# Folding the down weights of a two-layer gated network in two f16 passes, on one core

### Which function is being tuned?

```python
def fwht(x):                       # normalised Walsh-Hadamard transform over the last dim
    ...
    return (x / jnp.sqrt(jnp.asarray(n, x.dtype))).reshape(orig_shape)

def _L0_ffn_ref(input, SU_ug, SU_dp, Wscale_ug, Wscale_dp, W_up, W_gate, W_down):
    ...
    x = fwht(x * SU_ug) / SCALE
    x_up = x @ W_up.T * (Wscale_ug[:INTER] * SCALE)
    x_gate = x @ W_gate.T * (Wscale_ug[INTER:] * SCALE)
    x = jax.nn.silu(x_gate) * x_up
    x = fwht(x * SU_dp) / SCALE
    x = x @ W_down.T * (Wscale_dp * SCALE)
    return x.reshape(input.shape)
...
x = x + 0.5 * _L0_ffn_ref(_layernorm(x), ...)
x = x + _L0_attn_ref(_layernorm(x), ...)      # two decayed scans along the row, and a bias
x = x + 0.5 * _L0_ffn_ref(_layernorm(x), ...)
```

### Which lines change?

The fold of the down weights is made of two f16 products (high half, low half) with an f16 copy of `had`, instead of one fp32 product. So the transposed weights are split in two halves: ScalarE writes the high one, scaled by `wsc`, and VectorE the low one (`wdT_lo`, new). The scale must be known before the first split, so the maximum over the partitions and its broadcast on PE come one chunk sooner, and VectorE's `feta_scales` is ahead of the first fold. `wdT_copy` goes ahead of `act_hi` on ScalarE; `wd_hi_down` of the parts 2 and 3 goes to VectorE. GpSimd makes `hadh`. VectorE's work for chunks 0 to 10 is written out in order.

```diff
@@ gpsimd
-
+            pool.wait_ge(had_ready, 1)
+            pool.tensor_scalar(hadh[:, :], had[:, :], 1.0, None, ALU.mult).then_inc(hadh_ready, 1)
             pool.wait_ge(mx_ready, 1)
@@ tensor, wd_folds(r)
                 pe.wait_ge(wdT_ready, r + 1)
+                pe.wait_ge(hadh_ready, 1)
                 ...
-                pe.matmul(HWD[r][:, :], had[:, :], wdT[:, r % 2, :], start=True, stop=True).then_inc(wd_fold, 1)
+                for h in (HI, LO):
+                    mm = pe.matmul(HWD[r][:, :], hadh[:, :], wdT_u[:, r % 2, h], start=(h == HI), stop=(h == LO))
+                mm.then_inc(wd_fold, 1)
@@ tensor, prepare(K)
+                if K == 4:
+                    mx_transpose()
                 if K == 5:
-                    mx_transpose()
-                if K == 6:
                     mx_broadcast()
@@ scalar, wdT_copy(r)
                 sc.wait_ge(wd_T, r + 1)
+                sc.wait_ge(wsc_ready, 1)
                 if r >= 2:
                     sc.wait_ge(wd_fold, r - 1)
-                sc.copy(wdT[:, r % 2, :], TWD[r][:, :]).then_inc(wdT_ready, 1)
+                sc.activation(wdT_u[:, r % 2, HI], TWD[r][:, :], ACT.Copy, scale=wsc[:, 0:1]).then_inc(wdT_hi, 1)
@@ scalar, prepare(K), behind act_hi(K, K)
                 if 7 <= K < 10:
                     wd_hi(K - 7)
-                if 6 <= K < 10:
-                    wdT_copy(K - 6)
-                if 7 <= K < 11:
+                if 7 <= K < 9:
                     wd_hi_down(K - 7)
@@ scalar, the loop over K, ahead of act_hi(K, K)
+                if 6 <= K < 10:
+                    wdT_copy(K - 6)
@@ vector
+            def wdT_lo(r):
+                dve.wait_ge(wdT_hi, r + 1)
+                dve.scalar_tensor_tensor(wdT_u[:, r % 2, LO], TWD[r][:, :], wsc[:, 0:1], wdT_u[:, r % 2, HI],
+                                         ALU.mult, ALU.subtract).then_inc(wdT_ready, 1)
+
+            def wd_hi_down(r):
+                dve.wait_ge(wdhi_ready, 2 * r + 2)
+                dve.tensor_scalar(wdn[:, r:NC:4, HI_DN, :], wdn[:, r:NC:4, HI, :], 1.0 / LO_UP, None, ALU.mult)\
+                   .then_inc(wd_dn_ready, 1)
@@ vector, the order of chunks 2 to 10 (before: evict_up(K), act_lo(K-1, K-1), prepare(K))
+            w_lo(2)
+            evict_up(3)
+            act_lo(2, 2)
+            dve.wait_ge(wd_sq, 2)
+            dve.tensor_reduce(mx[:, 1:2], wdss[:, :], AX_X, ALU.max).then_inc(mx_ready, 1)
+            w_lo(3)
+            mx_over_partitions()
+            evict_up(4)
+            act_lo(3, 3)
+            mx_copy()
+            split_hi(1)
+            evict_up(5)
+            split_lo(1)
+            feta_scales()
+            wdT_lo(0)
+            act_lo(4, 4)
+            evict_up(6)
+            act_lo(5, 5)
+            dve.wait_ge(feta_ready, 1)
+            for r in range(2):
+                evict_up(7 + r)
+                act_lo(6 + r, 6 + r)
+                wdT_lo(1 + r)
+                wd_lo(r)
+            evict_up(9)
+            wdT_lo(3)
+            wd_lo(2)
+            wd_hi_down(2)
+            act_lo(8, 8)
+            evict_up(10)
+            wd_lo(3)
+            wd_hi_down(3)
+            act_lo(9, 9)
```

More of the change, by code:

```diff
@@ L37 @@
 NORM_MIN = 1e-18
+WDT_TOP = 2.0 ** 13
 XS = 2.0 ** 10
@@ L148, in macaron_kernel @@
         silx = sb("silx", [P, SLOT])
+        hadh = silx[:, 0:P // 2].bitcast(F16)
+        wdc, wdi, wsc, fw = (silx[:, P + i:P + i + 1] for i in range(4))
         xs0 = sb("xs0", [P, 5, 2, SLOT], F16)
@@ L283, in macaron_kernel @@
         had_ready = sem("had_ready")
+        hadh_ready = sem("hadh_ready")
         ident_ready = sem("ident_ready")
@@ L307, in macaron_kernel @@
         wd_T = sem("wd_T")
+        wsc_ready = sem("wsc_ready")
+        wdT_hi = sem("wdT_hi")
         wdT_ready = sem("wdT_ready")
@@ L1293, in _, with mx_over_partitions, mx_copy, feta_scales @@
             dve.tensor_reduce(mx[:, 0:1], fch[:, :], AX_X, ALU.max, apply_absolute_value=True).then_inc(mx_ready, 1)
-            def feta_scales():
+            def mx_over_partitions():
+                dve.wait_ge(mx_T, 1)
+                chained(dve.tensor_reduce(m2[:, :], T[0][0:2, 0:P], AX_X, ALU.max))
+                dve.tensor_scalar(m2d[:, :], ident[0:2, 0:2], m2[:, 0:1], None, ALU.mult).then_inc(m2d_ready, 1)
+            def mx_copy():
                 dve.wait_ge(mx_bcast, 1)
                 dve.tensor_copy(mxg[:, :], T[0][:, 0:2]).then_inc(mxg_ready, 1)
+            def feta_scales():
@@ L1299, in feta_scales @@
                 dve.wait_ge(wdnorm_ready, 1)
-                chained(dve.tensor_scalar(fall[:, :], wdnorm[:, :], NORM_MIN, mxg[:, 0:1], ALU.max, ALU.mult))
-                chained(dve.tensor_scalar(fall[:, :], fall[:, :], TINY, None, ALU.max))
+                chained(dve.tensor_scalar(wdc[:, :], wdnorm[:, :], NORM_MIN, None, ALU.max))
+                chained(dve.reciprocal(wdi[:, :], wdc[:, :]),
+                        dve.tensor_scalar(fall[:, :], wdc[:, :], mxg[:, 0:1], TINY, ALU.mult, ALU.max))
@@ L1302, in feta_scales @@
+                dve.tensor_scalar(wsc[:, :], wdi[:, :], WDT_TOP, None, ALU.mult).then_inc(wsc_ready, 1)
                 chained(dve.reciprocal(finv[:, :], fall[:, :]),
+                        dve.tensor_scalar(fw[:, :], wdc[:, :], F16_TOP / WD_TOP / WDT_TOP, None, ALU.mult),
                         dve.tensor_scalar(kdown[:, :], fall[:, :], 0.5 / 32.0 * WD_TOP / F16_TOP, None, ALU.mult))
-                dve.tensor_scalar(feta[:, :], fch[:, :], finv[:, 0:1], F16_TOP / WD_TOP, ALU.mult, ALU.mult)\
+                dve.tensor_scalar(feta[:, :], fch[:, :], finv[:, 0:1], fw[:, 0:1], ALU.mult, ALU.mult)\
@@ L1305, in feta_scales @@
                    .then_inc(feta_ready, 1)
[L1307 to L1326, removed]
@@ L1408, in mix_end @@
                 dve.tensor_tensor(xs[:, g, :, :], mixx, mixu, ALU.add).then_inc(x_mix, 1)
-            for K in range(KC):
+            evict_up(0)
+            w_lo(1)
+            dve.wait_ge(wd_in[1], 16)
+            dve.tensor_scalar(wds[:, 1, 1], wds[:, 0, 1], cols[:, C_WSD.start + 1:C_WSD.start + 2], None,
+                              ALU.mult).then_inc(wd_scaled[1], 1)
+            dve.wait_ge(wd_scaled[1], 1)
+            wd_butterfly(dve, 0, 1, wd_bfl[1])
+            evict_up(1)
+            act_lo(0, 0)
+            dve.wait_ge(x_in[1], 16)
+            layer_stats(PREP, 1)
+            mean_var(PREP, 1)
+            evict_up(2)
+            act_lo(1, 1)
+            w_lo(2)
[31 more added lines that the diff above has]
+            act_lo(9, 9)
+            for K in range(LAG, KC):
                 j, c = divmod(K, NC)
@@ L1426, in _ @@
                         x_unit_lo(dve, place_of(0, u))
-                if c == (3 if j == 1 else 1) and 1 <= j or K == 2:
+                if c == (3 if j == 1 else 1):
                     if j + 1 < NGRP:
@@ L1438, in _ @@
                     mean_var(MIX, g)
[L1439 to L1443, removed]
+                if c == (5 if j == 1 else 4) and j < NJC - 1:
                     split_hi(j + 1)
@@ L1453, in _ @@
                 evict_up(K)
-                if c == (5 if j == 1 else 4) and 1 <= j < NJC - 1 or K == 5:
+                if c == (5 if j == 1 else 4) and j < NJC - 1:
                     split_lo(j + 1)
[L1456 to L1461, removed]
+                act_lo(K - 1, K - 1)
                 if c == 5 and g is not None:
```

### What did one profiled run look like?

How to read it: one execution, slowest core, us unless ns; L and a number is a source line. 1 busy time by engine, 2 the same in 40 slices (tenths; PEclk the granted TensorE clock), 3 DMA queues, 4 the chain that set the end, 5 groups by cost and what they waited for, 6 DMA issues and landing times.

```text
span 521.1 us, 8392 instructions
## 1 busy us (share of the span) xinstructions
PE 511.0 (98%) x3138; PEld 311.2 (60%) x3138; DVE 408.7 (78%) x724; ACT 274.7 (53%) x485; POOL 172.5 (33%) x186
## 2 busy tenths in 40 slices
PE   7999999999999999999999999799999999999997
PEld 6545555655655655655655655455555565656686
DVE  8987766997989899798998998887687656465652
ACT  4996666435444363445437355357766675454510
POOL 1887989413022130401626054035403440000000
PEclk9999999999999999999999999999999999999999
DMA  7802020201102020110201205112510361000012
GB/s 253 348 7 42 1 42 2 40 2 21 20 1 41 1 42 0 22 22 1 42 1 29 53 1 82 21 41 41 102 42 1 81 99 44 1 29 13 1 42 81
DMA packets 48208, 22.83 MB, mean 44 GB/s; under 512 B 41996, under 2 KB 44840, under 8 KB 48168
## 3 DMA queue, kind: packets, MB, share of 16 engines
q1 hardware_dynamic: 48168, 22.31, 17.7%
HBM read 7.88 MB, written 4.19 MB: 23 GB/s over the span
## 4 chain that ended last, share of the span: by engine, by line
PE 89%; DVE 9%; issue 1%; ACT 1%; POOL 0%; DVEq 0%; ACTq 0%; POOLq 0%
PE Dn L768 26%; PE U L753 13%; PE G L753 13%; PE T L753 11%; PE U L792 7%; PE G L792 6%; PE T L792 5%; PE G L661 1%; PE T L768 1%; PE Dn L785 1%; PE G L768 1%; DVE wn L1390 1%; DVE xs L1385 1%; PE Dn L695 1%; DVE rmax L1184 1%
## 5 line engine op out<-in xcount | busy, mean ns | idle before, releaser
L768 PE MATMUL Dn<-wdn,act 128*128 128x256 f16 x1200 | 147.3, 273 | 0.2 <-DVE xs L1385 0.2
L1060 ACT ACTIVATE act<-a 128x512 f16<-128x512 f32 x110 | 69.2, 629 | 137.3 <-DVE a L1332 119.3
L768 PEld LDWEIGHTS Dn<-wdn,act 128*128 128x128 f16 x1200 | 117.3, 98 | 35.1 <-issue 0.7
L1337 DVE SCALAR_TENSOR_TENSOR act<-act,a 128x512 f16<-128x512 f16 x110 | 83.4, 759 | 0.1
L753 PE MATMUL G<-xT,wug 128*128 128x512 f16 x330 | 80.4, 379 | 0.2 <-DVE wug L1197 0.2
L753 PE MATMUL U<-xT,wug 128*128 128x512 f16 x330 | 80.2, 379 | 0.0
L500 POOL TENSOR_TENSOR nmean<-mv,mone 128x4 f32<-128x4 f32 x23 | 5.5, 240 | 200.5 <-DVE mv L1216 200.5
L753 PE MATMUL T<-xT,wug 128*128 128x512 f16 x276 | 63.3, 379 | 0.0
L1332 DVE SCALAR_TENSOR_TENSOR a<-U,beta,sil 128x512 f32<-128x512 f32 x57 | 42.5, 745 | 22.7 <-PE U L753 19.3
L753 PEld LDWEIGHTS U<-xT,wug 128*128 128x128 f16 x330 | 32.3, 98 | 38.9
L753 PEld LDWEIGHTS G<-xT,wug 128*128 128x128 f16 x330 | 32.1, 98 | 30.3 <-issue 1.6
(11 more groups left out here) (216 smaller groups left out, 771.7 us busy)
## 6 DMA issues: line engine op xcount, KB each, us to landing
xs<-in_L_attn_x_dram SPq DMA_DIRECT2D x7, 512.0 KB, 12.5
out_dram<-xs SPq DMA_DIRECT2D x14, 256.0 KB, 2.0
wn<-in_L_ffn_W_up_dram SPq DMA_DIRECT2D x4, 256.0 KB, 4.6
wn<-in_L_ffn_W_gate_dram SPq DMA_DIRECT2D x4, 256.0 KB, 4.8
wds<-in_L_ffn_W_down_dram SPq DMA_DIRECT2D x2, 512.0 KB, 7.2
xs<-in_L_attn_x_dram SPq DMA_DIRECT2D x2, 256.0 KB, 4.3
out_dram<-xs SPq DMA_DIRECT2D x4, 128.0 KB, 1.9
xT<-xhl SPq DMA_TRANSPOSE x19, 3.0
```

Source lines behind the costliest of these rows:

```text
L768: mm = pe.matmul(into[t // 2][:, (t % 2) * D:(t % 2 + 1) * D], acts[SLOT_OF[K]][:, a, t * P:(t + 1) * P], wdn[:, c, w, :], start=(c == 0 a ...
L1060: sc.activation(acts[SLOT_OF[K]][:, HI], a32[:, N % NB, :], ACT.Copy, scale=1.0 / LO_UP)\
L1337: dve.scalar_tensor_tensor(acts[SLOT_OF[K]][:, LO], acts[SLOT_OF[K]][:, HI], -LO_UP, a32[:, N % NB, :], ALU.mult, ALU.add).then_inc(alo_re ...
```

### How fast was the old version?

| | before |
|---|---|
| median of 3 runs | 522.89 us (522.78 to 523.87) |
| the profiled execution: own time / span | 523.74 / 521.1 us |
| PE busy | 511.0 us (98%), 3138 matmuls |
| DVE / ACT / POOL busy | 408.7 (78%) / 274.7 (53%) / 172.5 us (33%) |
| granted TensorE clock | 1.00 |
| chain that ended last | PE 89%, DVE 9%, issue 1%, ACT 1% |

### What was predicted before the run?

TensorE, running without a gap, was taken as the bound: four folds save 1.7 us, late VectorE steps give back nearly all, about 0.3 us stays. Forecast 522.6 us, within 521.4 to 524.0.

### Faster or slower?

New time over old: 1.0028, so close to no change.

| | before | after |
|---|---|---|
| median time | 523.32 us (12 runs) | 525.08 us (12 runs) |
| ratio, 95% interval | | 1.0028 (1.0016 to 1.0039) |
| the profiled execution: own time / span | 523.74 / 521.1 us | 524.05 / 522.1 us |
| PE busy | 511.0 us | 509.4 us |
| DVE / ACT / POOL busy | 408.7 / 274.7 / 172.5 us | 412.0 / 274.5 / 169.3 us |

The change makes the kernel slower by 0.28%, about 1.5 us (the two medians differ by 1.76). TensorE's busy time falls by 1.6 us, and the kernel still takes longer. Both profiled executions had the full clock, and their spans differ by 1.0 us.

The account below looks back on a forecast made before the run.

Parts of the forecast that it names:

- TensorE saves 4 x 0.43 = 1.7 us: Four down-weight folds on TensorE: each drops from 0.86 us in fp32 to 0.43 as two f16 products, saving 1.7 us.
- The second fold loses about 1 us: Early in the stage: the second fold's low half comes near 49 us where TensorE wants it near 48.2, about 1 us lost.
- The part put down to the scales: Before evicting chunk 6, VectorE finishes second x's low half, scales and first low half, so it evicts about 2.5 us later.
- ScalarE's round shortens from 3.83 to 3.35 us: ScalarE's round per chunk, 3.83 us, falls to about 3.35 with the transposed copy moved, under TensorE's new 3.46.
- VectorE's last scaled copy comes at 59.3 to 60.0 us: End of VectorE's chain: part 3's scaled copy at 59.3 to 60.0 us, TensorE possibly ready by 58.8 to 59.2.
- 0.3 us stays: At the first down product: nearly all of TensorE's 1.7 us saving is given back and about 0.3 us stays.
- the forecast's 59.4: Expected start of the first down product: 59.73 us before the change, with about 0.3 us of the saving staying.
- The way to the other side: GpSimd's earlier coefficient passes stretch VectorE's steps: first down product 61.3 us, time 524.4 us; slower by over 0.2% had 0.16.

### Why was the prediction wrong?

The measured outcome is 0.28% slower (523.32 to 525.08 us), and the main cause is a collision between GpSimd and VectorE. The change makes the maximum of the down weights sooner, GpSimd waits for that maximum and later goes on to sums over the up weights, so these sums started at 51.37 us instead of 54.78. There they met a VectorE step (the low half of chunk 7's activation) that stands ahead of the third fold's input, and it took 2.29 us instead of 0.68. The first down product, the mark for the end of the stage, came at 61.09 us instead of 59.73. With the sums cut to 8 columns and held back the step took 0.68 again, the mark was 60.22 and the kernel took 1.0006 (0.9996 to 1.0015) of the kernel before, against 1.0028 (1.0016 to 1.0039) with them. So the collision is 0.87 us of the 1.36 at the mark. That the sooner start alone is to blame is not shown: with all the work kept and the sums held back to 56.41 us the kernel took 1.0112 of before (mark 63.81), and no run had them at 54.78 in the changed kernel. The mark hangs on where the sums meet VectorE's steps, and VectorE's order changed as well.

- *TensorE saves 4 x 0.43 = 1.7 us.* Right: a fold took 0.43 us for 0.86, and TensorE was busy for 509.4 us instead of 511.0. But with only this part changed in the kernel before, the first down product came 0.46 us sooner and the time was 0.9987 of before: ScalarE's round of 3.83 us held the folds. So the offer was 0.5 us in the old order. In no run did the 1.7 us reach the mark: the earliest was 59.53 us, 0.20 sooner than before, with the sums cut and VectorE's eviction of chunk 10 moved back.
- *The second fold loses about 1 us, since VectorE is late behind the second x (the next 512 rows), the scales and the first low half.* Right in place, too small in size: the second fold came 0.69 us after TensorE wanted it, and there were gaps of 0.33 us ahead of the first fold and 0.49 ahead of chunk 8, which the prediction did not have; 1.5 us in all. The part put down to the scales was wrong: with the scale taken out of the way chunk 8 still started at 46.00 us, and it was the transposes of the second x that held it. VectorE's cast for them took 1.68 us instead of 0.68 beside GpSimd's butterflies, as read from the trace; no run takes it apart.
- *ScalarE's round shortens from 3.83 to 3.35 us, under TensorE's 3.46.* Nearly right: silu to silu was 3.48 to 3.51 us with the sums out of the way, just over TensorE's round, and the second and third fold 3.48 us apart.
- *VectorE's last scaled copy comes at 59.3 to 60.0 us and TensorE could be at the first down product by 58.8 to 59.2, so 0.3 us stays.* This is the step that failed. It counted VectorE's steps at the durations they have alone and put the price of meeting GpSimd at nothing. In the trace of before the low half of an activation took 0.68 us in some places and 1.41 (at 50.35 us) and more in others, beside GpSimd's passes, and the sum did not ask which of them GpSimd's shifted work would meet. The copy ended at 60.99 us, TensorE could have been at the first down product by 60.81, and that came at 61.09. With the sums out of the way the copy still ended at 60.11, and TensorE could have been there by 59.25: both just past the forecast's ranges. With the eviction of chunk 10 moved behind the copy as well it ended at 59.43 and the mark was 59.53, near the forecast's 59.4. So of the 1.7 us that the mark was off, 0.87 is the collision and 0.69 the eviction ahead of the copy, which the forecast had in its list and timed too short.
- *The way to the other side: GpSimd's passes over the coefficients, which come sooner, stretch VectorE's steps, first down product at 61.3, 524.4 us.* This is what happened in kind, at 61.09 us, but by the sums over the up weights. The passes over the coefficients ran from 43.72 to 49.54 us in the changed kernel, and the three low halves beside them took 0.68 us each. So the mark of 61.3 came close in part by luck. This way was left out of the likeliest time, and slower by over 0.2% had a chance of 0.16.
- The second, smaller cause is VectorE's order: it evicts chunk 10 ahead of the last low half and scaled copy. With that eviction moved behind them the changed kernel's first down product came 0.25 us sooner (ratio 1.0020, 1.0010 to 1.0031), and with the sums out of the way as well at 59.53 us, for 0.9997 (0.9986 to 1.0009).

From the first down product to the end 0.36 of the 1.36 us came back: the kernel before waits 0.2 us for an eviction of x between 62 and 100 us that is not among the changed kernel's waits, and the rest is open. That leaves the 1.0 us between the two spans at full clock. The medians differ by more, 1.76 us, and the rest is for the most part the granted clock. The mean clock of an execution was 1.000 or 0.997, and spans are best compared at one of them, since an execution takes 1.7 to 3.4 us more than its span. At 1.000 the median span was 521.1 us before (15 of 23 executions of one set) and 522.1 after (3 of 12); with the sums cut and held back it was 521.3 (5 of 10). At 0.997 it was 522.0, 523.3 and 522.2. So at equal clock the change costs 1.0 to 1.3 us, as far as sets of different runs can be put side by side, and 0.8 to 1.1 of it goes with the collision. The changed kernel had the lower clock more often; why stays open.

The Trainium skill, "SBUF — State Buffer", section "SBUF: two separate sides", says that VectorE and GpSimd share a pair of SBUF ports, and that a VectorE instruction with two SBUF inputs and a GpSimd instruction that reads SBUF lock each other out, whoever starts first holding the pair for its whole instruction. The trace agrees for the sums. The stretched step reads both its inputs from SBUF (0.68 to 2.29 us, and 0.84 once GpSimd's passes were a quarter as long), while the low halves that read one input from PSUM took 0.73 to 0.75 us in every place, under GpSimd's sums too. It doesn't agree for the passes over the coefficients, beside which the same step took 0.68 us; the last section has the rows.

### What carries over to other kernels?

When a change lets an engine off the critical path start sooner, follow its whole queue forward: list what it will do in the new window, and which steps of its neighbour read SBUF there. Do the same for a VectorE step that moves. GpSimd and VectorE should be planned as a pair, and a VectorE chain that ends a stage should be costed with one GpSimd instruction's length (here 2.1 us) laid over its worst place. Holding the work back or cutting it up doesn't mend such a collision by itself: with all the work kept, both were slower here (1.0112 and 1.0058), as GpSimd then met the end of VectorE's chain. The neighbour's own order is worth a look too: moving one eviction behind the last step that TensorE waits for gave 0.69 us at the mark once the collision was gone. Before paying other engines for work taken from the busiest one, put the cheaper instruction alone into the old kernel and see what reaches the end: here it was 0.46 us of 1.72.

### What did the runs show of the hardware?

**How long VectorE is locked out depends on the GpSimd instruction.** The step is the low half of an activation, 128x512 in f16 with both inputs in SBUF, 0.68 us alone. Its duration less 0.68, added to its start, is when it could go ahead. Beside the sums (`TENSOR_TENSOR`, 2.12 us a pass) that was 1.99 us after the pass began in the changed kernel (51.37 and 51.75, 2.29 us), and 1.98 with the low halves left out (51.53 and 51.84, 2.35 us): nearly the whole pass. Beside the passes over the coefficients (`TENSOR_SCALAR`, 2.86 us for the first) it was 0.98 us after the pass began, with the low halves left out:

```profile
44.00 5.69 POOL L550 TENSOR_SCALAR coef<-coef,dclip 128x1024 f32<-128x1024 f32 x2 [0.17 <-POOL dclip L546]
44.12 1.54 DVE L1348 SCALAR_TENSOR_TENSOR act<-act,a 128x512 f16<-128x512 f16 x1
```

and 0.98 again with the early scale undone (43.76 and 44.27, 1.15 us). In the changed kernel the pass began at 43.72 and the step at 44.88, 1.16 us later, and it took 0.68. So the share of a GpSimd pass that stands in VectorE's way was nearly all for one kind and about a third for the other, an estimate from these rows, and a profile's spans on GpSimd are rough; why they differ is not shown.

**The granted clock fell after a wait that always had nearly the same length, and only in some executions.** Near 330 us, in the second network, TensorE waits 2.56 to 2.58 us for a copy of ScalarE in every kernel. Windows of the changed kernel (first fence) and of the one with only the eviction of chunk 10 moved (second); columns are the window, its length, busy time of PE, PEld (TensorE's weight loads), DVE, ACT and POOL, granted clock, DMA share, GB/s:

```profile
332.00:334.00 2.00, 1.07 (x5) 0.51 (x6) 1.90 (x3) 1.39 (x3) 0.00 (x0) 1.00 0.00 0
334.00:336.00 2.00, 1.71 (x14) 1.18 (x12) 1.90 (x3) 0.69 (x1) 0.00 (x0) 1.00 0.00 0
```

```profile
332.00:334.00 2.00, 1.31 (x4) 0.51 (x5) 1.90 (x3) 1.15 (x3) 0.00 (x0) 0.74 0.00 0
334.00:336.00 2.00, 2.00 (x8) 1.06 (x7) 1.84 (x3) 0.69 (x1) 0.00 (x0) 0.50 0.00 0
336.00:338.00 2.00, 2.00 (x14) 1.27 (x12) 0.17 (x1) 0.00 (x0) 0.00 (x0) 0.90 0.00 0
```

The first keeps 2.4 GHz, the second works at half of it for a while and comes back, after the same wait. An execution with a mean clock of 0.997 is about 1 us longer (median 524.33 us against 523.32 for the kernel before). It came in 22 of 57 executions of the kernel before, in 9 of 12 of the changed one, and in 9 of 10 with the eviction moved. All four traces at 0.997 have the dip at this place; in the other executions its place is not known. The Trainium skill, "TensorE: Matmul & The Clock Gate", section "HAM oscillation — how this bites in real kernels", tells of a clock that halves when TensorE waits between stretches of matmuls. The rows agree in kind; here it halved behind the wait of 2.57 us in some executions and not in others.
